# Attention steps rescheduled, early weight loads, a halved last product, and no reader-less matmul in the attention-only steps

## The diff under test

It moves the query, key and value projections of the next block to other steps (7, 8, 13, 14 and 3, 5 of 16, for 5, 7, 12, 13 and 3, 8), with their loads and the load and split of x. The high halves of query and key go to DRAM in two transfers with a broadcast source in place of three. The raw loads of the first three ring slots are issued before the loop, and their splits and stores come a step later. Of the first two units of the h1 product, three quarters of the second are computed before the last quarter of the first. The splits of the last stage's first inputs move into the loop on VectorE and start four steps later, and the w3 split is at a later step. In the last block, the last unit of the h2 product is computed in two halves of 256 tokens, in two banks, with the two w3 products between and behind them. The matmul of steps 2 to 23 whose output nobody reads (identity by cosine table, 128x512) is left out.

```diff
@@ -37,15 +37,16 @@
-QK_A = (5 - 16, 12 - 16)
-QK_B = (7 - 16, 13 - 16)
-V_STEP = (3 - 16, 8 - 16)
+QK_A = (7 - 16, 13 - 16)
+QK_B = (8 - 16, 14 - 16)
+V_STEP = (3 - 16, 5 - 16)
 HEAD_STEP = (7, 11, 15, 19)
 LOAD_X = 10
-SPLIT_X = 15 - 32
-QK_LOAD = (12 - 16, 13 - 16, 2, 4)
+SPLIT_X = 16 - 32
+QK_LOAD = (13 - 16, 13 - 16, 3, 4)
+QK_STORES = 4 * 16
@@ -62,15 +63,20 @@
 HIGH_STEP = {1: (0,), 2: (1,), 3: (2, 3), 4: (4, 5), 5: (6,), 6: (7,)}
-H1_STEP = (7, 8, 10, 11, 12, 14, 15, 16)
+H1_STEP = (8, 8, 10, 11, 12, 14, 15, 16)
+H_FIRST = ((0, 0), (0, 1), (0, 2), (1, 0), (1, 1), (1, 2), (0, 3), (1, 3))
 SLOTS = 12
 SLOT_COLS = 4 * 2 * P
+SLOT_STEP = (-2, -1, 0, 2, 3, 4, 6, 8, 8, 10, 11, 12)
+RAW_STEP = (3, 6, 9) + tuple(FFN_AT + (4 * j - 6) // 3 for j in range(NRING, SLOTS))
 STEP_END = FFN_AT + 16 * NB + 1
 W3_STEP = 16 * NB + 6
-H1_LOAD = 16 * NB + 9
+W3_SPLIT = 16 * NB + 22
+H1_LOAD = 16 * NB + 13
 FIRST_ROPE = (1, 2)
+HALVES = (slice(0, TB // 2), slice(TB // 2, TB))
 WO_STEP = 6
@@ -303,10 +309,6 @@
-        def raw_step(j):
-
-            return 2 + 3 * j - FFN_AT if j < NRING else (4 * j - 6) // 3
-
         block = ctx.enter_context(nc.Block())
@@ -329,9 +331,10 @@
                         sp.wait_ge(qk_in[g % NQK], 64 * (g // NQK + 1))
-                sp.dma_start(rows_d[hf][:, 0], qk_hi[:].bitcast(F32)).then_inc(qk_out, 16)
-                sp.dma_start(rows_d[hf][0:64, 1], qk_hi[0:64].bitcast(F32)).then_inc(qk_out, 16)
-                sp.dma_start(rows_d[hf][64:128, 2], qk_hi[64:128].bitcast(F32)).then_inc(qk_out, 16)
+                for rows, parts in ((slice(0, 64), slice(0, 2)), (slice(64, 128), slice(0, 3, 2))):
+                    sp.dma_start(rows_d[hf][rows, parts],
+                                 qk_hi[rows].bitcast(F32).unsqueeze(1).broadcast_to([64, 2, 2, TB])
+                                 ).then_inc(qk_out, 16)
@@ -342,7 +345,7 @@
                 g, hf = 4 * b + hg, hg // 2
-                sp.wait_ge(qk_out, 80 * (2 * b + hf + 1))
+                sp.wait_ge(qk_out, QK_STORES * (2 * b + hf + 1))
                 wait_count(sp, score_done, 8 * (g - 2))
@@ -416,6 +419,8 @@
             load_qk(0, 1)
+            for j in range(NRING):
+                load_weights(0, j)
@@ -423,7 +428,7 @@
                 if m == 3:
-                    sp.wait_ge(qk_out, 80 * 2 * NB)
+                    sp.wait_ge(qk_out, QK_STORES * 2 * NB)
                 if m == 4:
@@ -432,12 +437,12 @@
                 for j in range(SLOTS):
-                    b = ffn_block(T, (4 * j - 6) // 3)
+                    b = ffn_block(T, SLOT_STEP[j])
                     if b is not None and b > 0:
                         load_weights(b, j)
-                    if T == FFN_AT + raw_step(j):
+                    if j >= NRING and T == RAW_STEP[j]:
                         load_weights(0, j)
-                    if T == FFN_AT + raw_step(j) + 2:
+                    if T == RAW_STEP[j] + 2:
                         store_weights(j)
@@ -653,12 +658,14 @@
-                idx = q if q < GLU_UNITS else GLU_UNITS + (q - GLU_UNITS) // 4
-                j = q // 4
-                part = 0 if q < GLU_UNITS else q % 4
+                if q < GLU_UNITS:
+                    idx, part, j = q, 0, q // 4
+                else:
+                    h, part = H_FIRST[q - GLU_UNITS] if q < GLU_UNITS + 8 else divmod(q - GLU_UNITS, 4)
+                    idx, j = GLU_UNITS + h, GLU_UNITS // 4 + h
                 if q == 0:
                     pe.wait_ge(bx_ready, KD * (b + 1))
-                if q % 4 == 0:
+                if (q % 4 if q < GLU_UNITS else part) == 0:
                     ring_ready(b, j)
@@ -717,8 +724,6 @@
                     pe.wait_ge(rope_read, 3)
-                if FIRST_ROPE[1] <= T < FFN_AT:
-                    warm(ident_s[:, :], cos_s[:], 1)
                 b, f = divmod(T - FFN_AT, STEPS)
@@ -728,8 +733,11 @@
+                halved = b == NB - 1 and m == KH - 1
                 pe.wait_ge(h2_split, KH * b + m + 1)
                 for t in range(NT):
+                    if halved and t == 2:
+                        pe.wait_ge(h2_split, KH * NB + 1)
                     if m == 0 and t % 2 == 0:
@@ -742,6 +750,16 @@
+            def second(b, m, acc, tok):
+
+                for k in range(KH):
+                    if m == 0:
+                        pe.wait_ge(h1_split, KH * b + k + 1)
+                    for n, (w, a) in enumerate(passes(wh2_hi[m][:, k * P:(k + 1) * P], wh2_lo[m][:, k * P:(k + 1) * P],
+                                                      h1_hi[b % 2][:, k, tok], h1_lo[b % 2][:, k, tok])):
+                        mm = pe.matmul(acc[:, tok], w, a, start=(k == 0 and n == 0), stop=(k == KH - 1 and n == 2))
+                mm.then_inc(h2_mm, 1)
+
             pe.wait_ge(head_read, NG * NB)
@@ -751,22 +769,19 @@
                         pe.wait_ge(h2_ready, KH * b + m - 1)
-                    for k in range(KH):
-                        if m == 0:
-                            pe.wait_ge(h1_split, KH * b + k + 1)
-                        for n, (w, a) in enumerate(passes(wh2_hi[m][:, k * P:(k + 1) * P],
-                                                          wh2_lo[m][:, k * P:(k + 1) * P],
-                                                          h1_hi[b % 2][:, k, :], h1_lo[b % 2][:, k, :])):
-                            mm = pe.matmul(ps_ffn[m % 2][:, :], w, a, start=(k == 0 and n == 0),
-                                           stop=(k == KH - 1 and n == 2))
-                    mm.then_inc(h2_mm, 1)
+                    if b == NB - 1 and m == KH - 1:
+                        second(b, m, ps_ffn[1], HALVES[0])
+                        third(b, m - 1)
+                        second(b, m, ps_ffn[2], HALVES[1])
+                        third(b, m)
+                        continue
+                    second(b, m, ps_ffn[m % 2], slice(0, TB))
                     if b == 0 and m == 1:
                         third(b - 1, KH - 1)
-            third(NB - 1, KH - 1)
@@ -781,7 +796,7 @@
                 act.wait_ge(rope_sum, n + 1)
-                wait_count(act, qk_out, 80 * n)
+                wait_count(act, qk_out, QK_STORES * n)
                 act.activation(qk_hi[:], rope_p[:], ACT.Copy).then_inc(qk_high, 1)
@@ -899,7 +914,7 @@
                 for j in range(SLOTS):
-                    if T == FFN_AT + raw_step(j) + 1:
+                    if T == RAW_STEP[j] + 1:
                         weight_top(j)
@@ -911,14 +926,14 @@
                     act.activation(wh2_hi[m][:], wh2_raw[m][:], ACT.Copy).then_inc(wc_hi, 1)
-                if T == W3_STEP + 2:
+                if T == W3_SPLIT:
                     act.wait_ge(w3_scaled, 1)
             for b in range(NB):
-                for m in range(KH):
+                for m in range(KH if b < NB - 1 else KH - 1):
                     act.wait_ge(h2_mm, KH * b + m + 1)
@@ -928,6 +943,14 @@
                         split_h1(b + 1, m)
+            act.wait_ge(h2_split, KH * NB - 2)
+            act.wait_ge(w3_done, KH * NB - 2)
+            for half in range(2):
+                act.wait_ge(h2_mm, KH * NB + half)
+                act.activation(h2_s[1][:, HALVES[half]], ps_ffn[1 + half][:, HALVES[half]], ACT.Gelu,
+                               scale=sh2_s[:, KH - 1:KH]).then_inc(h2_ready, 1)
+                act.wait_ge(h2_ready, KH * NB + half)
+                act.activation(h2_hi[1][:, HALVES[half]], h2_s[1][:, HALVES[half]], ACT.Copy).then_inc(h2_hi_ready, 1)
@@ -936,7 +959,7 @@
                 wait_count(dve, qk_low, n)
-                wait_count(dve, qk_out, 80 * n)
+                wait_count(dve, qk_out, QK_STORES * n)
                 dve.tensor_tensor(rope_p[:, 0, :], src[:, :], cos_s[:], ALU.mult)
@@ -1044,6 +1067,12 @@
                 dve.tensor_copy(xT_hi[:], xT_raw[:]).then_inc(xT_hi_ready, 1)
+
+            def split_h1(b, k):
+
+                dve.wait_ge(h1_hi_ready, KH * b + k + 1)
+                dve.tensor_tensor(h1_lo[b % 2][:, k, :], h1_in[k % 4][:], h1_hi[b % 2][:, k, :].bitcast(F32),
+                                  ALU.subtract).then_inc(h1_split, 1)
@@ -1140,15 +1169,11 @@
                                       ALU.subtract).then_inc(wc_split, 1)
-                if T == W3_STEP + 2:
+                if H1_LOAD + 1 <= T < H1_LOAD + 1 + KH:
+                    split_h1(0, T - H1_LOAD - 1)
+                if T == W3_SPLIT:
                     dve.wait_ge(wc_hi, KH + 1)
                     dve.tensor_tensor(w3_lo[:], w3_raw[:], w3_hi[:].bitcast(F32), ALU.subtract).then_inc(wc_split, 1)
-
-            def split_h1(b, k):
-
-                dve.wait_ge(h1_hi_ready, KH * b + k + 1)
-                dve.tensor_tensor(h1_lo[b % 2][:, k, :], h1_in[k % 4][:], h1_hi[b % 2][:, k, :].bitcast(F32),
-                                  ALU.subtract).then_inc(h1_split, 1)
@@ -1161,10 +1186,8 @@
-            for k in range(KH):
-                split_h1(0, k)
             for b in range(NB):
```

(10 more changed lines are left out.)

## The computation

```python
# x: (8, 512, 256); 16 heads of 16 features; causal window of 128
q, k, v = split(x @ Wqkv);  q, k = rope(q, k)
scores = where(0 <= i_q - i_k <= 127, q k^T / sqrt(16), -inf)
x = layernorm(x + (softmax(scores) @ v) @ Wout)
h = silu((x @ w1.T) * s1) * ((x @ w2.T) * s2)   # 256 -> 1024
h = gelu((h @ h1.T) * sh1)                      # 1024 -> 1024
h = gelu((h @ h2.T) * sh2)                      # 1024 -> 1024
x = layernorm(x + (h @ w3.T) * s3)              # 1024 -> 256
```

## Baseline

| | |
|---|---|
| median of 3 runs | 1406.62 us (1405.85 to 1408.24) |
| profiled execution, its own time | 1405.49 us |
| its span in the profile | 1403.7 us |
| TensorE busy | 1329.7 us (95%) |
| VectorE, ScalarE, GpSimd busy | 674.4, 608.1, 400.7 us |
| granted TensorE clock, mean | 0.978 of full speed |
| idle of TensorE before the products of L679 | 9.1 us for h_lo, 6.2 us for silu_s |

### Its profile

The page is one execution under the profiler, slowest core; times in us unless marked ns, Lnnn a source line. Parts: engine busy times, 40 slices in busy tenths (PEclk is TensorE's granted clock), DMA queues, the critical chain, the costliest instruction groups (busy, mean ns, idle before and its releaser), DMA issues.

```text
span 1403.7 us, 21130 instructions
## 1 busy us (share of the span) xinstructions
PE 1329.7 (95%) x7352; PEld 1031.1 (73%) x7352; DVE 674.4 (48%) x1358; ACT 608.1 (43%) x1770; POOL 400.7 (29%) x459
## 2 busy tenths in 40 slices
PE   5687889999999999999999999999999999999997
PEld 3444667767767767767767767788888888888886
DVE  4467764665664664664665763511223133233222
ACT  2455654553554554454455551523333333333321
POOL 1454475443343343353352241400001011011000
PEclk7789999999999999999999999999999999999999
DMA  6564379678578578488479647672122121121100
GB/s 189 137 194 122 102 252 314 233 221 253 185 228 262 166 244 262 158 243 268 152 228 299 231 143 263 237 250 90 38 68 62 44 68 46 60 68 38 53 31 15
DMA packets 90138, 228.82 MB, mean 163 GB/s; under 512 B 11312, under 2 KB 20144, under 8 KB 89904
## 3 DMA queue, kind: packets, MB, share of 16 engines
q1 hardware_dynamic: 90032, 227.47, 51.7%
HBM read 156.12 MB, written 62.91 MB: 156 GB/s over the span
## 4 chain that ended last, share of the span: by engine, by line
PE 84%; POOL 4%; DVE 3%; ACT 3%; DMA 2%; issue 2%; SPq 2%; DVEq 0%; ACTq 0%; POOLq 0%
PE bank L679 35%; PE bank L760 25%; PE bank L738 6%; PE bank L605 4%; PE bank L591 3%; PE bank L618 3%; PE bank L517 2%; PE bank L537 2%; PE bank L526 1%; ACT prob L802 1%; DMA qk_d<-rope_q 1%; PE bank L686 1%; POOL rope_q L1198 1%; POOL ring_lo L1215 1%; POOL rope_p L1190 1%
## 5 line engine op out<-in xcount | busy, mean ns | idle before, releaser
L679 PE MATMUL bank<-h_hi,ring_hi 128*128 128x512 f32 x512 | 207.5, 405 | 11.4 <-POOL h_lo L1209 9.1
L1242 POOL TENSOR_TENSOR prob<-prob,inv 128x512 f32<-128x512 f32 x128 | 133.0, 1041 | 262.4 <-DVE inv L985 262.4
L679 PE MATMUL bank<-h_lo,ring_hi 128*128 128x512 f32 x512 | 200.7, 392 | 0.0
L679 PE MATMUL bank<-h_hi,ring_lo 128*128 128x512 f32 x512 | 200.3, 391 | 0.0
L760 PE MATMUL bank<-h_hi,wh_hi 128*128 128x512 f32 x512 | 200.0, 391 | 0.0
L760 PE MATMUL bank<-h_lo,wh_hi 128*128 128x512 f32 x512 | 199.9, 390 | 0.0
L760 PE MATMUL bank<-h_hi,wh_lo 128*128 128x512 f32 x512 | 199.2, 389 | 0.0
L802 ACT ACTIVATE prob<-merged_s,low 128x128 f32<-128x128 f32 x512 | 198.6, 399 | 0.2 <-DVE low L965 0.2
L1169 DVE TENSOR_TENSOR h_lo<-h_s,h_hi 128x512 fp32r<-128x512 f32 x64 | 44.3, 692 | 313.8 <-ACT h_hi L928 313.8
L975 DVE COPY_PREDICATED probT<-lower_s,bank 128x512 f32<-128x512 uint8 x128 | 93.8, 733 | 184.9 <-PE bank L605 184.9
L792 ACT ACTIVATE merged_s<-bank 128x256 f32<-128x256 f32 x192 | 63.0, 380 | 274.3 <-PE bank L591 274.1
(11 more groups left out here) (115 smaller groups left out, 2533.0 us busy)
## 6 DMA issues: line engine op xcount, KB each, us to landing
ring_hi<-w_hi_d SPq DMA_DIRECT2D x84, 512.0 KB, 4.5
ring_lo<-w_lo_d SPq DMA_DIRECT2D x84, 512.0 KB, 5.9
qk_s<-qk_d SPq DMA_DIRECT2D x128, 192.0 KB, 6.0
h_d<-h_s SPq DMA_DIRECT2D x64, 256.0 KB, 5.2
h_in<-h_d SPq DMA_DIRECT2D x64, 256.0 KB, 2.8
qk_d<-qk_hi SPq DMA_DIRECT2D x16, 512.0 KB, 6.3
qk_d<-qk_hi SPq DMA_DIRECT2D x32, 256.0 KB, 6.6
qk_d<-rope_q SPq DMA_DIRECT2D x32, 256.0 KB, 4.2
```

The costliest lines, as they stand in the source:

```text
L679: mm = pe.matmul(acc[:, :], w, a, start=(first and n == 0), stop=(last and n == 2))
L1242: pool.tensor_tensor(p[:], p[:], inv[T % 2][:].unsqueeze(2).broadcast_to([P, GH, P]), ALU.mult).then_inc(prob_ready, 1)
```

## On the chip

The kernel now needs 1.7% less time.

| | before | changed |
|---|---|---|
| median | 1407.43 us (1405.85 to 1409.24, 4 runs) | 1383.85 us (1381.07 to 1385.48, 4 runs) |
| ratio to before | | 0.983 (95% interval 0.9808 to 0.9852) |
| span in the profile | 1403.7 us | 1381.0 us |
| first score matmul at | 29.2 us | 31.5 us |
| start stage: from there to the first feed-forward product | 122.1 us | 108.2 us |

The change takes 23.6 us off (1407.43 - 1383.85), 1.7%. The spans differ by 22.7 us: +2.3 before the first score, -13.9 in the start stage, -11.0 in the mixed stage, -0.1 in the last.

What follows compares the result with a forecast made beforehand. It saw a start bound by a chain of transfers and splits, a mixed stage with TensorE 98% busy, and a last product chain. Start -6, mixed -7, end -1 took 1406.6 to 1392.6 us, range 1380 to 1403.

Steps and rivals of the forecast that it cites:

- the raw weights: Start: a 7.73 us load queued behind query and key stores; issuing the first three before the loop wins 6 us.
- the merged stores: Start: six high stores of the first blocks become four; with later, more even projection steps, 3 us more won.
- the halved product: End: halving the last product lets its first half be read earlier, for -1 us.
- the net loss of 3 us by the clock: Start: removing the reader-less matmul gives about 2 us, but more time at the low clock loses perhaps 5 us.
- The reader-less matmul: Start: it stands on the chain with 2.01 us in one step, so leaving it out gives about 2 us.
- The strongest way to the other side: Start into mixed stage: low clock costs 50 us of other matmuls some 25 more, ending about 1413 us; slower 0.08.
- The order of the h1 pieces: Mixed stage: three quarters of the next unit first covers nearly all of 9.1 us waiting for low halves, -7 us.
- The waits for silu: Mixed stage: these waits, 6.2 us, stay.

## Afterwards

### Why the prediction was right, and where its terms were off

The forecast was 1392.6 us, 1380 to 1403; the kernel took 1383.85 us against 1407.43. Direction and range held. The gain was 23.6 us where 14 were summed up. The mechanisms named were mostly the right ones, but it was partly luck that the sum came so near: the raw weights were worth more than twice their term, the merged stores and the halved product nothing that shows, and the net loss of 3 us by the clock did not come.

**The main cause, in two parts of about equal size.** First, the start, where attention runs alone: from the first score matmul to the first feed-forward product the stage fell from 122.1 to 108.2 us, because the raw weights of the first three ring slots (three pieces of 512 KB) were loaded before the loop, and split and stored one step later. With load, split and store of these pieces alone put back, the stage took 122.6 us and the kernel 1399.6 us, 15.7 us more. Second, the mixed stage fell from 800.3 to 789.3 us, 9.1 us of it by TensorE's waits for the last low halves of the h1 product's input, which went to nothing; with the pieces of that product in their old order and the projections at their old steps the waits were 9.1 us again and the kernel took 1398.7 us, 14.9 us more. The two sum to 30.6 us, more than the whole gain of 23.6, because the change also leaves out the matmul that nobody reads, and under the old schedule that costs time: the kernel before took 1411.9 us without it for 1406.3 with it, and 1411.9 is 28.0 us over the changed kernel. The sum is an estimate from separate runs; the two parts were not undone together.

**The raw load, forecast at 6 us of one load's 7.73 us on the chain: the right cause, sized too small.** With the loads alone put back inside the loop the kernel took 1391.6 us, 7.8 us more. What failed was reading the price of the queue from that one piece. The program has one engine issue the transfers in order, and it waits in place. In the kernel before it stood 39.9 us before weight stores that needed GpSimd's splits, with the query and key stores behind them, and ScalarE, in order too, stood 13.3 us for the raw weights with the work of the step behind it. The later split and store, to which the forecast gave no term, gave another 8.0 us by medians (4.6 us by the stage in the profiles), counted with the loads inside the loop. The Trainium skill, in "PSUM — Partial Sum Buffer", section "Engine vs sequencer instructions", says that the queues of ScalarE, VectorE and GpSimdE are strict FIFO; the trace agrees as far as one wait of 13.3 us, with nothing of ScalarE's run before it ended, can show.

**Merged stores and more even steps, forecast at 3 us: not seen in the time.** With the old steps of the projections the kernel took 1386.3 us, 2.4 us more, with intervals that overlap. In the first round trip the three high stores took 1.53 us to issue (0.33 + 0.51 + 0.69) and the two merged ones 1.29, but the store of the low halves behind them took 1.94 us to issue for 1.04, and landed in 5.04 us for 3.79:

```profile
16.59 0.69 SPq L335
17.33 0.60 SPq L335
17.97 1.94 SPq L342
19.95 5.04 DMA qk_d<-rope_q
```

Before, the last two were these:

```profile
18.18 1.04 SPq L339
19.26 3.79 DMA qk_d<-rope_q
```

So from the first high store's issue to the landing this round trip took 8.4 us for 6.5, and the first score came 2.3 us later (31.5 for 29.2). The stores were not undone alone, but the traces leave little else: in all seven kernels with merged stores, also those with the raw loads back inside the loop, with the old projection steps or with the reader-less matmul, the store of the low halves took 1.94 us to issue and 5.0 to 5.1 us to land there; in both kernels with three stores it took 1.04 or 1.05 us and 3.8 us. For later trips the traces give no such answer: one on the changed kernel's chain took 8.4 us (78.3 to 86.7), one on that of the kernel before 8.3 us (47.4 to 55.8), and one of 9.5 us (49.1 to 58.6) had merged stores and the old handling of the raw weights.

**The reader-less matmul, forecast at 2 us gained and some 5 us lost by the clock: the balance was near zero here.** The mechanism held: without it the granted clock of the start stage fell from 0.85 to 0.72, between the two levels of 1.2 and 2.4 GHz. But by the two chains it got back 4.8 us of that matmul's own time, more than the 2 us forecast, and paid 4.9 us in the others, as forecast; with it put back the kernel took 1385.1 us for 1383.9, no difference that can be told. The strongest way to the other side, that some 50 us of other matmuls would take 25 us more, failed in size: with it they were busy for 60.5 us (88.4 less 28.0 for the reader-less one) and without it for 75.3, 14.9 us more, and two thirds of that was off the chain. In the kernel before the same removal is a loss, 1411.9 us for 1406.3: there the chain got back 3.7 us and paid 13.1. The matmul is worth what the schedule around it makes it. The Trainium skill, in "TensorE: Matmul & The Clock Gate", section "What's actually happening", says that the clock is either half or full, never between; the trace agrees in the stretches where it rests, 0.50 from 100 to 110 us in the changed kernel and 1.00 in the whole mixed stage.

**The order of the h1 pieces, forecast at 7 us: 7.1 us when it alone is undone.** The mechanism was as forecast, seven waits of up to 1.4 us for the low halves of the activations. The new order covered all 9.1 us, and it is not alone in it: without it, the new steps of the projections still hid 3.5 us. The stage as a whole became 11.0 us shorter, 9.0 us of it less idle time; the other 2.0 us are less busy time, about what kernels with one and the same schedule of that stage differ by (774.7 to 776.6 us busy). The waits for silu stayed at 6.2 us, as forecast.

**The halved last product, forecast at 1 us: 0.1 us.** It was not undone alone; this is read from the two traces, from the start of the last unit to the end (18.5 and 18.4 us). The halves took 2.88 and 2.90 us for 5.48 us of the whole, 0.3 us more. Behind them the three short operations (activation, high half, low half) took 1.3 us on half the columns for 2.1 us, and the 1.0 us of w3 products ahead of the addition went from the chain. But the step that the forecast left out is what lies between the halves: the twelve w3 matmuls of the unit before, 1.44 us, which earlier ran while ScalarE and VectorE worked, now stand on the chain. Up to another 0.6 us is held back on VectorE, which takes the low half of the second product first: the first half's w3 products ended at about 1370.5 us, and the addition that reads them began at 1371.13, behind that split.

**What had no term.** The earlier splits of the last stage's first inputs and the later w3 split were not undone alone; the last stage took 452.0 us for 452.1, so nothing of them shows.

### What to carry to other kernels

Where one engine issues all transfers in order, read what it stands waiting for and what lies behind that wait: a store placed a step later, or a load issued ahead of the loop, can be worth twice the piece that the chain names (here 15.7 us for a piece of 7.73). When several places are late for the same reason, undo changes in pairs as well as alone, since either of two can hide a wait. Before a last product is halved, ask what work ran in the shadow of its output and where it goes. A matmul that only keeps the clock up should be tried again after each change of schedule: it costs its own time on the chain and gives back the others', and both sums move.

### What the runs showed of the hardware

A product cut from 512 to two times 256 columns took 5.78 us for 5.48 (24 matmuls and two times 24), so halving the columns halved the time of a matmul to within 6%, at a granted clock of 1.00 in both stretches. Removing 44 reader-less matmul passes (29.6 us of 93.1 busy in the start stage of the kernel before) cut the granted clock there from 0.81 to 0.63, while TensorE's busy share went from 0.76 to 0.67. Two transfers of 512 KB with a broadcast source, in place of one of 512 KB and two of 256 KB, had the next store take 0.9 us longer to issue and 1.2 us longer to land in the first round trip, in seven traces against two.
